# Attention: the three score banks are counted over four heads, not anew in each head

**Profile.** One profiled execution on the slowest core, in us unless ns is written; L12 is line 12 of the kernel. 1 busy time (PEld: TensorE's weight loads), 2 busy tenths in 40 slices (PEclk: granted clock), 3 DMA queues, 4 the chain that ended last, 5 costly groups with the idle time before them and its releaser, 6 DMA issues. The chain is left out here.

```text
span 1175.0 us, 36380 instructions
## 1 busy us (share of the span) xinstructions
PE 988.4 (84%) x11682; PEld 554.5 (47%) x11683; DVE 919.6 (78%) x1749; ACT 712.0 (61%) x1542; POOL 386.7 (33%) x492
## 2 busy tenths in 40 slices
PE   5569993661799999999999999999999987729997
PEld 4469993330233333333333333333333336619996
DVE  6647774753999999999999999999999917737885
ACT  1034441341588888888888888888888871114443
POOL 2723433333232332332332233233233221533443
PEclk9999997775799999999999999999999997759999
DMA  9411113464122222222222222222222227332220
GB/s 324 150 37 46 39 43 86 119 179 133 34 64 74 71 62 70 62 70 66 69 72 57 72 61 74 66 67 70 61 71 62 66 72 260 113 113 66 65 69 26
DMA packets 78413, 99.29 MB, mean 85 GB/s; under 512 B 16731, under 2 KB 60385, under 8 KB 77712
## 3 DMA queue, kind: packets, MB, share of 16 engines
q1 hardware_dynamic: 72608, 87.41, 25.8%
q0 software_dynamic: 5056, 10.53, 2.5%
q10 hardware_dynamic: 704, 0.79, 0.3%
HBM read 69.02 MB, written 33.27 MB: 87 GB/s over the span
## 5 line engine op out<-in xcount | busy, mean ns | idle before, releaser
L984 DVE TENSOR_REDUCE nmax<-psS 128x1 f32<-128x1024 f32 x512 | 600.7, 1216 | 53.8 <-PE psS L924 48.5
L998 ACT ACTIVATE prob<-psE 128x512 f32<-128x512 f32 x1024 | 551.7, 598 | 114.3 <-PE psE L909 110.5
L909 PE MATMUL psE<-qop,kop 122*32 122x512 bf16 x4096 | 316.5, 385 | 10.7 <-ACT prob L998 4.5
L1039 POOL TENSOR_TENSOR prob<-prob,const 128x512 f32<-128x512 f32 x128 | 163.2, 1275 | 453.4 <-ACT prob L998 453.4
L942 PE MATMUL psV<-prob,vst 128*9 128x256 f32 x4096 | 265.6, 379 | 7.3 <-ACT osum L1006 6.9
L924 PE MATMUL psS<-maxop 32*128 32x512 bf16 x1024 | 167.3, 393 | 44.9 <-DVE mpart L967 25.7
L909 PEld LDWEIGHTS psE<-qop,kop 122*32 122x32 bf16 x4096 | 92.0, 95 | 153.2 <-ACT prob L998 72.8
L942 PEld LDWEIGHTS psV<-prob,vst 128*9 128x9 f32 x4096 | 102.0, 90 | 119.9 <-issue 15.9
L924 PEld LDWEIGHTS psS<-maxop 32*128 32x128 bf16 x1024 | 45.2, 91 | 194.5 <-issue 117.6
L751 ACT ACTIVATE siga<-psGa,w1sa 128x128 f32<-128x128 f32 x156 | 44.6, 368 | 63.4 <-PE psGa L659 63.4
L751 ACT ACTIVATE sigb<-psGb,w1sb 128x128 f32<-128x128 f32 x156 | 44.6, 368 | 60.6 <-PE psGb L659 60.6
(11 more groups left out here) (159 smaller groups left out, 952.4 us busy)
## 6 DMA issues: line engine op xcount, KB each, us to landing
maxop<-qk_parts SPq DMA_DIRECT2D x256, 64.0 KB, 2.2
qk_parts<-part_attend SPq DMA_DIRECT2D x80, 128.0 KB, 2.4
qop<-qk_parts SPq DMA_DIRECT2D x64, 144.0 KB
kop<-qk_parts SPq DMA_DIRECT2D x64, 144.0 KB
weighted_sums<-osum SPq DMA_DIRECT2D x64, 128.0 KB
xsb<-sorted_b SPq DMA_DIRECT2D x39, 128.5 KB, 2.0
w1a<-in_w SPq DMA_DIRECT2D x1, 4128.0 KB, 19.8
w1b<-in_w SPq DMA_DIRECT2D x1, 4128.0 KB, 14.3
```

Of the source, the lines that this page charges most:

```text
L909: last = nc.tensor.matmul(psE[BANK[n]][32 * c:32 * c + 32, :], kop[b][0:TROWS, lo:lo + 32], qop[b][0:TROWS, half * HALF:(half + 1) * HALF] ...
L984: nc.vector.tensor_reduce(nmax[r % 2][:, qt:qt + 1], psS[n % 2][:], AX.XY, ALU.max, negate=True).then_inc(s_max, 1)
L998: nc.scalar.activation(prob[r % 2][:, lo:lo + HALF], psE[BANK[n]][:], ACT.Exp).then_inc(s_exp, 1)
L1039: nc.gpsimd.tensor_tensor(dst, dst, diag[:, 4 * h:4 * h + 4, :], ALU.mult).then_inc(s_diag, 1)
```

**Timings so far.**

- time, median of 3: 1176.14 us (1175.2 to 1176.85)
- the profiled execution's own time: 1176.85 us
- its span in the trace: 1175.0 us
- TensorE busy: 988.4 us (84%)
- VectorE busy: 919.6 us (78%)
- ScalarE busy: 712.0 us (61%)
- GpSimd busy: 386.7 us (33%)
- row maxima on VectorE (line 984): 512 of 1216 ns, 600.7 us
- exponentials on ScalarE (line 998): 1024 of 598 ns, 551.7 us

**Computes.**

```python
qkv = (x @ w_qkv).reshape(B, L, 3, H, Dh)
...
attn = jnp.einsum('bhid,bhjd->bhij', q, k) * scale
attn = attn + phi_bias(L)[None, None]
attn = jax.nn.softmax(attn, axis=-1)
out = jnp.einsum('bhij,bhjd->bhid', attn, v)
```

**Change tried.** The banks were numbered by the half modulo 3 anew in each head; 16 halves leave a remainder of one, so the last half of a head and the first half of the next shared bank 0. Now they are numbered modulo 3 through the 64 halves of four heads, and the last of these 64 has bank 1. The ages follow from the numbering:

| halves | age before | age after |
|---|---|---|
| first half of a head | 1 | 3 (4 in the first head of four) |
| second half of a head | 4 | 3 (2 in the first head of four) |
| third half of a head | 4 | 3 (4 in the first head of four) |
| last half of a head | 3 | 3 (2 in the fourth head of four) |
| all others | 3 | 3 |

No instruction's shape or number changes, and no order.

```diff
-        BANK = [n % 3 for n in range(16)]
-        BANK_AGE = [min(a for a in range(1, 17) if BANK[(n - a) % 16] == BANK[n]) for n in range(16)]
+        TURN = 16 * NBUF
+        BANK = [n % 3 for n in range(TURN - 1)] + [1]
+        BANK_AGE = [min(a for a in range(1, TURN) if BANK[n - a] == BANK[n]) for n in range(TURN)]
...
                         n = 2 * kt + half
+                        turn = 16 * b + n
...
-                        if later(at, 0, 1) or n >= BANK_AGE[n]:
-                            pe.wait_ge(s_exp, 16 * i + n + 1 - BANK_AGE[n])
+                        if later(at, 0, 1) or n >= BANK_AGE[turn]:
+                            pe.wait_ge(s_exp, 16 * i + n + 1 - BANK_AGE[turn])
...
-                            last = nc.tensor.matmul(psE[BANK[n]][32 * c:32 * c + 32, :],
+                            last = nc.tensor.matmul(psE[BANK[turn]][32 * c:32 * c + 32, :],
...
-                        nc.scalar.activation(prob[r % 2][:, lo:lo + HALF], psE[BANK[n]][:],
+                        nc.scalar.activation(prob[r % 2][:, lo:lo + HALF], psE[BANK[16 * (r % NBUF) + n]][:],
```

**After the run.** Run time went down by 1.1%.

The kernel takes 1163.18 us (median of 4 runs, 1161.75 to 1163.88) against 1175.75 us for the kernel before in the same comparison: a ratio of 0.989, 95% interval 0.9873 to 0.9908, or 12.6 us less. The clock has no part in it: the granted TensorE clock is 1.00 over attention in both traces.

The account below looks back on a forecast made before the run. The prediction took VectorE's row maxima, with the TensorE order that feeds them, to bound attention. It counted 46 boundaries x 0.5 us = 23 us of gain, took off 2 us, and gave 1155 us, range 1145 to 1168 us.

Parts of the forecast that it names:

- The wait and its removal: At head boundaries, the first half's 0.61 us wait for the exponential sharing bank 0 should go in three of four heads.
- The fourth boundary: At every fourth head boundary, two halves of age 2 should each wait some 0.3 us, so this boundary keeps its cost.
- The size of the gain: Over attention's freed head boundaries: 46 x 0.5 us = 23 us, less 2 us, giving 1155 us.
- the other 0.27 us of idle time a head: VectorE's idle time before maxima, beyond the boundary's 0.5 of 0.77 us a head, was to stay.
- gain that turns into other waits: In attention, a little gain may become other waits, VectorE's work and TensorE's order having nearly the same period: 2 us off.
- The other side: Freed boundaries only move their stall, fourth ones cost 2 us: 1199 us at worst, 1180 in part; slower by over 0.2%: 0.05.

**Why the prediction was right in its direction and range and too high in the gain.**

The prediction was 1155 us with a range of 1145 to 1168 us; measured were 1163.18 us, against 1175.75 us for the kernel before.

**The wait and its removal: right.** The prediction said that the first half of a head waits 0.61 us for the exponential just before it because both use one PSUM bank, that this lies on the path, and that an age of 3 removes it in three of four heads. In the trace of the kernel after no wait shows at those boundaries, and those heads fall from 10.31 to 10.02 us. The Trainium skill, Perfetto Trace Analysis, section Matmuls, asks that independent groups of matmuls rotate through different PSUM banks, so that emptying one overlaps the next group; the trace agrees, by 0.29 us a head.

**The fourth boundary: right in its cost, half right in how it comes about.** The prediction said that at every fourth boundary two halves of age 2 wait some 0.3 us each and together cost what the old wait did. That head is 10.39 us after and 10.38 us before. But only one of the two shows a wait: the last half stands 0.40 us for its exponential, the second half of the next head not at all. With the exponentials cut to half their columns that head falls to 10.10 us, so the cost is indeed a wait for ScalarE.

**The size of the gain: the step that failed.** VectorE stood idle about 0.5 us at a boundary (0.41 and 0.59 us at the two that were read). The sum took all of it as the gain of a freed boundary, kept the other 0.27 us of idle time a head unchanged, and took off 2 us for gain that turns into other waits: 46 x 0.5 - 2 = 21 us, or 1155 us. Measured was 12.6 us, 1163.18 us: 0.29 us a boundary. The idle time of VectorE did not all leave with its cause; part of it came back one step on. The sum's term for this was 2 us in all, without a working; measured it is about 10 us (0.21 us at each of 46 boundaries). That 1163.18 us still lies in the range, 5 us from its slow end, is the width of the range and not its reasoning: no bound of it had been worked out from such a loop.

**The main cause of the measured size.** Freed from the boundary, a head is held at 10.02 us by a loop between TensorE's fixed order and the two buffers of `psS`. Call a quarter of a head a block: two halves, two `score`, two halves, one group of weighted sums. The second `score` of a block waits until VectorE has read its buffer; TensorE then runs halves, weighted sums and halves before the next block's first `score`; VectorE starts two maxima on it; only then is the buffer of the second `score` after that free. This takes 2.17 + 0.43 + 2.35 + 0.06 = 5.01 us for two blocks, where four maxima take 4.75 us. So TensorE's weight load waits 0.36 us for VectorE and VectorE 0.26 us for TensorE by turns, and neither is busy all the time. In the Trainium skill, PSUM — Partial Sum Buffer, section Engine vs sequencer instructions, matmuls start and complete in program order; the trace agrees: the first `score` of a block starts after the halves that stand ahead of it in the program (605.02 against 604.48 us), though VectorE stands idle 0.26 us for it.

The number that shows it: with an eighth of the weighted sums left out, 0.11 us a block, the loop shrank from 5.01 to 4.90 us and the head by 0.21 us, to 9.80. That is twice 0.11, for the two loops of a head, and not four times, as it would be if all of TensorE's blocks counted. With half of each exponential's columns left out, the heads stayed at 10.02 us, so neither ScalarE nor its three banks hold them. And with a quarter of the weighted sums left out, VectorE's idle time for scores falls from 27.4 us to 5.9 us over some 60 heads: its own pace is the bound then. There the new numbering is worth 0.50 us a freed boundary (10.09 against 9.59 us) and 26.8 us in all (1160.7 against 1133.9 us). So the 0.5 us of the prediction is the worth of the wait where only VectorE's own work stands behind it; here the loop stood behind it and kept 0.21 us of each. Of the loop's terms only the weighted sums were changed by a run; the others are read from the trace.

**The other side,** priced at 1180 to 1199 us, was that the freed boundaries only move their stall to VectorE's next wait for scores and that each fourth boundary costs 2 us. The first of these is what ate part of the gain, but it kept 0.21 us of 0.50 and not all of it. The second did not come: that head is no longer than it was (10.39 against 10.38 us).

**What to carry to other kernels.**

A wait on the path is worth at most the distance to the next constraint, not its own length. Before pricing it, follow the order once round without it: if engine A waits for B and, a block later, B for A, add up the chain from a buffer's release to its next release; if no other chain is longer, that sum is the period that will be left for the blocks it spans, even when no engine is busy all the time. And when a ring of buffers does not divide the work of a loop body, count it on through the body, so that the remainder falls on one boundary and not on each.

**What the runs showed that was not expected.**

- One head in four is longer by some 0.08 us even where no wait of age 2 is left to explain it: in the kernel before (10.38 against 10.31 us), with the old numbering and a quarter of the weighted sums left out (10.18 against 10.09), and with the cut exponentials (10.10 against 10.02). At that boundary the next head's first maximum starts 0.52 us after its scores, in the kernel before as in the kernel after (627.72 to 628.24 above); at the other places where VectorE waits for scores it is 0.43 to 0.44 us (605.02 to 605.45 above). The kernel before:

```profile
635.41 0.56 PE L924 MATMUL psS<-maxop 32*128 32x512 bf16 x4
...
635.93 2.35 DVE L984 TENSOR_REDUCE nmax<-psS 128x1 f32<-128x1024 f32 x2 [0.41 <-PE psS L924]
```

  So the extra time lies between TensorE's scores and the start of VectorE's maximum. The loop body holds four heads, so its turn on VectorE may be the reason; no run tried it.
- With weighted sums of 192 columns in place of 256 and the old numbering, heads lost only 0.22 us (10.31 to 10.09), with the new one 0.43 us (10.02 to 9.59): the same saving on TensorE counts half where the boundary wait still stands in each head. There the weight load at the boundary stands 0.71 to 0.72 us for its exponential, where it stood 0.61 us with the full sums. That four exponentials set the length of that block is a reading of the trace, not shown by a run.
